# Weight maxima earlier in the token stage, their sharing moved from GpSimd to TensorE, and the weights split during the token stage

### What is the reference?

```python
x = x + tanh(g_xattn) * causal_attention(layernorm(x), ctx, ctx)      # 16 heads of 16
h = layernorm(x)
probs = softmax(h @ gate_w)                                           # (4096, 32)
w, sel = top_k(probs, 8); w = w / sum(w)
# for each expert e, over the tokens that chose it (at most 2048):
y_e = (silu(h @ w_gate[e]) * (h @ w_up[e])) @ w_down[e]
x = x + tanh(g_ffn) * sum_e w_e * y_e
```

### What was edited?

The sharing of the maxima over the partitions no longer is an all-reduce on GpSimd: TensorE transposes the 128x3 maxima, VectorE reduces them and puts them on a diagonal, and a matmul with ones spreads them again, all in step 20. The 24 maxima are taken in steps 8 to 19, two in each (before: two in every second step from 5 to 27). The scales are made in step 20 instead of 33. The splitting of the weights runs in steps 21 to 34, one piece in even and two in odd steps, 21 in all, and three pieces stay for after the loop (before: two each in steps 33 and 34, twenty after). Groups 1 and 2 are now routed within their own step, as group 0 was. In the expert stage ScalarE's queue issues the second tile's load of the first six pairs, which SyncE's queue issued before.

```diff
--- before.py
+++ after.py
@@ -13,7 +13,6 @@
 ALU = mybir.AluOpType
 ACT = mybir.ActivationFunctionType
 AX = mybir.AxisListType
-RMAX = bass.bass_isa.ReduceOp.max
 
 HEADS = 16
 TOP_K = 8
@@ -172,7 +171,8 @@
             stage = [sbuf(phase, f"stage{i}", [P, WPIECE * D], F32) for i in range(RINGW)]
             wmax24 = sbuf(phase, "wmax24", [P, 3 * NWP], F32)
             wmax = sbuf(phase, "wmax", [P, 3], F32)
-            wmax_all = sbuf(phase, "wmax_all", [P, 3], F32)
+            wtop = sbuf(phase, "wtop", [3, 1], F32)
+            wdiag = sbuf(phase, "wdiag", [3, 3], F32)
             inv2 = sbuf(phase, "inv2", [P, 3], F32)
 
             cnt = sbuf(phase, "cnt", [E, 1], I32)
@@ -196,6 +196,8 @@
             pos_ps = r_ps[:, 2 * E:4 * E].rearrange("p (t e) -> p t e", t=2)
             rank_ps = r_ps[:, 4 * E:6 * E].rearrange("p (t e) -> p t e", t=2)
             mkT_ps = r_ps[0:E, 6 * E:6 * E + P].bitcast(BF16)
+            wT_ps = turn[0:3, 0, :]
+            wmax_ps = turn[:, 1, 0:3]
             n_ps = r_ps[0:E, 0:1]
             s0_ps = r_ps[0:E, 1:2]
             rows_ps = o_ps[0:1, 0:NL]
@@ -217,8 +219,8 @@
                 "xn2_done", "xt2_done", "xTf_done", "xh_done", "xl_done", "lg_done"))
             pick_step, ex_done, mkT_done, mkT_copied, place_done, weigh_step, routed = (sem(n) for n in (
                 "pick_step", "ex_done", "mkT_done", "mkT_copied", "place_done", "weigh_step", "routed"))
-            wmax_step, wmax_done, wmax_shared, scale_step, hi_done, lo_done = (sem(n) for n in (
-                "wmax_step", "wmax_done", "wmax_shared", "scale_step", "hi_done", "lo_done"))
+            wmax_step, wmax_done, wmax_turned, wmax_top, wmax_shared, scale_step, hi_done, lo_done = (sem(n) for n in (
+                "wmax_step", "wmax_done", "wmax_turned", "wmax_top", "wmax_shared", "scale_step", "hi_done", "lo_done"))
             n_done, s0_done, sums_done, list_step = (sem(n) for n in ("n_done", "s0_done", "sums_done", "list_step"))
             lt_step = sem("lt_step")
             sc_set, cum_set, pad_set, v_set = sem("sc_set"), sem("cum_set"), sem("pad_set"), sem("v_set")
@@ -230,10 +232,13 @@
             PICK, WEIGH, NEWTON = 6, 10, 3
             LN_STEPS = 4 + 3 * NEWTON
             GROUP_OF = {2 * g + 3: g for g in range(NG)}
-            MAX_OF = {5 + 2 * i: range(2 * i, 2 * i + 2) for i in range(3 * NWP // 2)}
-            MAX_LAST, SHARED_AFTER, SCALES_AT = 27, 25, NT + 1
-            SPLIT_OF = {NT + 1: range(0, 2), NT + 2: range(2, 4)}
-            SPLIT_LAST = range(4, 3 * NWP)
+            EARLY = 3
+            MAX_OF = {8 + i: range(2 * i, 2 * i + 2) for i in range(3 * NWP // 2)}
+            MAX_LAST, SHARE_AT = 19, 20
+            SPLIT_AT = [k for k in range(SHARE_AT + 1, NT + 3) for i in range(1 + k % 2)]
+            SPLIT_OF = {k: range(SPLIT_AT.index(k), SPLIT_AT.index(k) + 1 + k % 2) for k in set(SPLIT_AT)}
+            SPLIT_LAST = range(len(SPLIT_AT), 3 * NWP)
+            assert MAX_OF[MAX_LAST][-1] == 3 * NWP - 1
 
             def has(j):
                 return 0 <= j < NT
@@ -448,30 +453,42 @@
                         g, late = GROUP_OF.get(k), GROUP_OF.get(k - 1)
                         if has(k - 1):
                             turn_exp(k - 1, 0)
-                        if g == 0:
-                            turn_x(0)
+                        early = g is not None and g < EARLY
+                        behind = late if late is not None and late >= EARLY else None
+                        if early:
+                            turn_x(g)
                         if has(k - 1):
                             turn_exp(k - 1, 1)
-                        if g == 0:
-                            gate(0)
+                        if early:
+                            gate(g)
                         if has(k - 1):
                             values(k - 1)
-                        if g == 0:
-                            turn_marks(0)
+                        if early:
+                            turn_marks(g)
                         if has(k + 1):
                             scores(k + 1)
-                        if g == 0:
-                            places(0)
-                        if late:
-                            turn_marks(late)
-                        if g:
+                        if early:
+                            places(g)
+                        if behind is not None:
+                            turn_marks(behind)
+                        if k == SHARE_AT:
+                            pe.wait_ge(wmax_done, 1)
+                            pe.wait_ge(xTf_done, turned_before(k + 2))
+                            pe.wait_ge(q_done, k + 2)
+                            pe.wait_ge(k_done, k + 2)
+                            nc.tensor.transpose(wT_ps, wmax[:, :], identf[:, :]).then_inc(wmax_turned, 1)
+                            pe.wait_ge(wmax_top, 2)
+                            nc.tensor.matmul(wmax_ps, onesf[0:3, :], wdiag[:, :], start=True, stop=True).then_inc(wmax_shared, 1)
+                            places(behind)
+                            pe.wait_ge(scale_step, 1)
+                        if g is not None and not early:
                             turn_x(g)
                         if has(k + 2):
                             turn_qk(k + 2)
-                        if g:
+                        if g is not None and not early:
                             gate(g)
-                        if late:
-                            places(late)
+                        if behind is not None and k != SHARE_AT:
+                            places(behind)
 
                     pe.wait_ge(weigh_step, WEIGH * NG)
                     for t in range(2):
@@ -586,37 +603,39 @@
                     act.wait_ge(v_set, 3)
                     for k in range(STEPS):
                         g, late = GROUP_OF.get(k), GROUP_OF.get(k - 1)
+                        early = g is not None and g < EARLY
+                        behind = late if late is not None and late >= EARLY else None
                         if has(k - 1):
                             turned_exp(k - 1, 0)
-                        if g == 0:
-                            features(0)
+                        if early:
+                            features(g)
                         if has(k - 1):
                             turned_exp(k - 1, 1)
                         if k == 2:
                             queries(3)
                             keys(3)
                             norm(4)
-                        if g == 0:
-                            high(0)
-                            high(1)
-                            gate_exps(0)
-                            marks(0)
+                        if early:
+                            high(2 * g)
+                            high(2 * g + 1)
+                            gate_exps(g)
+                            marks(g)
                         if has(k):
                             exps(k)
                         if k == 0:
                             norm(2)
-                        if g:
+                        if g is not None and not early:
                             features(g)
-                        if late:
-                            marks(late)
+                        if behind is not None:
+                            marks(behind)
                         if has(k):
                             spread_values(k)
                         if has(k + 2) and k != 1:
                             queries(k + 2)
                             keys(k + 2)
-                        if late:
-                            gate_exps(late)
-                        if g:
+                        if behind is not None:
+                            gate_exps(behind)
+                        if g is not None and not early:
                             high(2 * g)
                             high(2 * g + 1)
                         if has(k + 3) and k != 1:
@@ -781,9 +800,15 @@
                         nc.vector.tensor_reduce(wmax24[0:rows, i:i + 1], stage[b][0:rows, 0:n][:, None, :], AX.X, ALU.max,
                                                 apply_absolute_value=True).then_inc(wmax_step, 1)
 
+                    def share():
+                        dve.wait_ge(wmax_turned, 1)
+                        nc.vector.tensor_reduce(wtop[:, :], wT_ps, AX.X, ALU.max).then_inc(wmax_top, 1)
+                        dve.wait_ge(wmax_top, 1)
+                        nc.vector.tensor_scalar(wdiag[:, :], identf[0:3, 0:3], wtop[:, 0:1], None, ALU.mult).then_inc(wmax_top, 1)
+
                     def scales():
                         dve.wait_ge(wmax_shared, 1)
-                        nc.vector.tensor_scalar(pow2[:, :].bitcast(I32), wmax_all[:, :].bitcast(I32), 0x7F800000, None,
+                        nc.vector.tensor_scalar(pow2[:, :].bitcast(I32), wmax_ps.bitcast(I32), 0x7F800000, None,
```

(52 more changed lines are left out.)

### What did one profiled run look like?

One profiled execution on the slowest core, in us unless ns is written; L12 is line 12 of the kernel. 1 busy time (PEld: TensorE's weight loads), 2 busy tenths in 40 slices (PEclk: granted clock), 3 DMA queues, 4 the chain that ended last, 5 costly groups with the idle time before them and its releaser, 6 DMA issues.

```text
span 896.6 us, 26979 instructions
## 1 busy us (share of the span) xinstructions
PE 678.7 (76%) x7387; PEld 543.6 (61%) x7387; DVE 708.7 (79%) x2210; ACT 567.5 (63%) x1469; POOL 545.6 (61%) x587
## 2 busy tenths in 40 slices
PE   1778777866877742007999999999999999937676
PEld 1556655655766630006777878777887888725454
DVE  6789999999999867625888888888888888827676
ACT  4898878877888834524776777777777777710000
POOL 3054777777777757871777777677777677740000
PEclk9855555555555555557999999999999999969999
DMA  9646678766666326945777777777777777649997
GB/s 227 180 148 197 220 236 259 246 227 196 198 205 220 128 85 189 296 162 144 220 232 221 222 217 222 219 225 225 227 223 220 214 223 227 187 186 414 420 421 309
DMA packets 137741, 202.62 MB, mean 226 GB/s; under 512 B 50560, under 2 KB 114048, under 8 KB 133504
## 3 DMA queue, kind: packets, MB, share of 16 engines
q1 hardware_dynamic: 106880, 119.08, 45.7%
q0 software_dynamic: 26112, 77.63, 23.1%
q10 hardware_dynamic: 4608, 4.20, 1.3%
HBM read 114.07 MB, written 86.77 MB: 224 GB/s over the span
## 4 chain that ended last, share of the span: by engine, by line
PE 42%; DMA 8%; issue 2%; DVE 2%; ACT 1%; POOL 0%; DVEq 0%; SPq 0%; ACTq 0%; POOLq 0%
PE gu_ps L1073 19%; PE y_ps L1094 10%; DMA yl<-ytab 8%; PE xT_ps L1062 7%; PE hT_ps L1084 4%; PE y_ps L1120 2%; POOL ytab L1243 0%; DVE yb L1205 0%; DVE hf L1190 0%; DVE xT L1172 0%; DMA ytab<-yb,ids 0%; ACT hb L1142 0%; DMA xt<-xg 0%; ACT hT L1148 0%; DVEq L1190 0%
## 5 line engine op out<-in xcount | busy, mean ns | idle before, releaser
L1243 POOL DMA_INDIRECT ytab<-yb,ids x288 | 278.6, 967 | 115.0 <-issue 88.5
L988 POOL DMA_INDIRECT xg<-xrow,slots x256 | 258.0, 1008 | 118.2 <-issue 74.9
L1073 PE MATMUL gu_ps<-wgu,xT 128*128 x1728 | 191.9, 248 | 9.2 <-issue 2.3
L1073 PEld LDWEIGHTS gu_ps<-wgu,xT 128*128 128x128 f16 x1728 | 129.2, 97 | 68.9 <-issue 47.1
L1062 PE MATMUL xT_ps<-identh,xt 128*128 128x128 f16 x1152 | 88.7, 220 | 53.9 <-DMA xt<-xg 53.9
L536 ACT ACTIVATE pr<-sc,nmax 128x64 f32<-128x64 f32 x512 | 125.3, 338 | 0.9 <-DVE nmax L673 0.9
L1094 PE MATMUL y_ps<-wdn,hT 96*128 x864 | 118.2, 272 | 0.1
L1142 ACT ACTIVATE hb<-hf,wfac 128x192 f16<-128x192 f32 x144 | 65.5, 455 | 72.1 <-DVE hf L1190 72.1
L1062 PEld LDWEIGHTS xT_ps<-identh,xt 128*128 128x128 f16 x1152 | 74.9, 99 | 54.7 <-DMA xt<-xg 54.7
L1190 DVE SCALAR_TENSOR_TENSOR hf<-gu_ps,xt,sg 128x96 f32<-128x96 f32 x288 | 83.3, 314 | 22.2 <-issue 21.4
L1129 ACT ACTIVATE xT<-xT_ps 128x512 f16<-128x512 f16 x144 | 85.9, 597 | 23.3 <-PE xT_ps L1062 20.4
(11 more groups left out here) (176 smaller groups left out, 1068.7 us busy)
## 6 DMA issues: line engine op xcount, KB each, us to landing
xt<-xg SPq DMA_DIRECT2D x288, 152.0 KB
yl<-ytab SPq DMA_DIRECT2D x32, 1024.0 KB, 9.1
cdup<-in_ctx_dram SPq DMA_DIRECT2D x64, 128.0 KB
stage<-in_L_ffn_w_gate_dram SPq DMA_DIRECT2D x16, 384.0 KB, 5.0
stage<-in_L_ffn_w_up_dram SPq DMA_DIRECT2D x16, 384.0 KB, 5.2
stage<-in_L_ffn_w_down_dram SPq DMA_DIRECT2D x16, 384.0 KB, 5.7
xg<-zrow SPq DMA_DIRECT2D x32, 152.0 KB
ytab<-yb,ids POOLq DMA_INDIRECT x288
```

The lines of the kernel that those rows point to most:

```text
L988: nc.gpsimd.indirect_dma_start(xg, bass.IndirectOffsetOnAxis(ap=slots[b][:, j % 2, c:c + 1], axis=0), xrow[:, j % XR, :], None).then_inc(s ...
L1073: last = nc.tensor.matmul(gu_ps[b][:, t * GU:(t + 1) * GU], xT[b][:, t, src + half, :], wgu[:, part, half, bass.ds(at, GU)], start=(i == 0 ...
L1243: nc.gpsimd.indirect_dma_start(ytab_all, bass.IndirectOffsetOnAxis(ap=ids[q % RI][:, t:t + 1], axis=0), yb[r][:, t, :], None).then_inc(yb_ ...
```

### How long did it take before?

| | |
|---|---|
| median of 3 runs | 894.68 us (894.31 to 896.05) |
| profiled execution | 898.64 us, its span 896.6 us |
| TensorE busy | 678.7 us (76%) |
| VectorE busy | 708.7 us (79%) |
| ScalarE busy | 567.5 us (63%) |
| GpSimd busy | 545.6 us (61%) |
| granted TensorE clock, mean | 0.793 |

### What was predicted before the run?

GpSimd's backlog sets the expert stage's start; after the change the last slots come at 375 us and the last scatter ends 20.3 us later, at 395.5 instead of 401.5: -6 us, so 888.5 us, range 880 to 898.

### Faster or slower?

About level: a run takes 0.5% more time than it did.

The changed kernel takes 900.29 us (median of 6, 899.21 to 902.13), the kernel before beside it 896.15 us (median of 6, 894.31 to 897.76). The ratio is 1.005, with an interval of 1.0037 to 1.0063: slower by half a per cent, about 4 us. The two profiled executions, 900.32 and 898.64 us, stand only 1.7 us apart, because the one of before was a long one of its kind; differences between the two traces are therefore read stage by stage.

The account below looks back on a forecast made before the run.

Parts of the forecast that it names:

- GpSimd's scatters, and not the last slots, set the start of the expert stage before the change: Token stage: last group's slots ready at 343.3 us, its last scatter starts at 400.5 us, so GpSimd's backlog decides.
- The 8.3 us wait for the second group's slots goes away: Token stage, GpSimd: the change removes its 8.3 us wait for the second group's slots.
- About 6.3 us around the all-reduce go away: Token stage, GpSimd: the change removes a hole of about 6.3 us around the all-reduce.
- Spreading the second weight load helps the scatters: Token stage, GpSimd: the change spreads the second weight load, under which one scatter took 5.38 us.
- the scatter of 5.38 us: Token stage, GpSimd: one scatter that took 5.38 us under the second weight load, against 1.27 us each.
- The splits in the stage delay the last slots by 22 us: Token stage, VectorE: 18 more pieces split ahead of the last group's slots, 1.24 us each on average, all 22 us added.
- the other terms: Last slots: 3 us maxima round trip, 4 us routing waits, 3 us where both engines are full; 343 + 32 = 375 us.
- at most 8 us free per 100: Token stage: VectorE has at most 8 us free per 100, so all 22 us of splits count as added.
- GpSimd alone to end 15 to 20 us sooner: Token stage: with its two holes gone and the load spread, GpSimd by itself could end 15 to 20 us sooner.
- 3 us for the round trip of the sharing through TensorE: Token stage: the maxima's round trip through TensorE adds 3 us before the last slots.
- 4 us for routing two further groups within their step: Token stage: waits of the two further groups routed within their step add 4 us before the last slots.
- A second queue for the first rows of the expert stage is worth nothing certain: Expert stage: the second queue for its first rows gains nothing certain; the stage keeps its length.

### Why was the prediction wrong?

The forecast was 888.5 us (880 to 898), faster; the kernel became slower, 900.29 against 896.15 us, a ratio of 1.005 (1.0037 to 1.0063).

**The main cause is the pace of the weight maxima.** The kernel works on groups of two tiles. In the token stage GpSimd's scatters are the last to end, and they can't start before VectorE has made a group's slots. With two maxima in each of steps 8 to 19 instead of two in every second step, VectorE does 20.1 instead of 9.0 us of them between the slots of group 3 and of group 8. The slots of group 8 come at 233.9 instead of 218.6 us, and GpSimd, which never waited for slots from group 2 on before the change, waits for slots before groups 3, 4, 7 and 8 and starts group 8 11.4 us late. With every second maximum reading 4 columns instead of a whole piece and the rest of the change left in, the last scatter starts 9.1 us earlier and the kernel takes 891.87 us, 0.6% less than the kernel before (ratio 0.9924 to 0.9957). With the complete maxima at their old pace, and so the sharing at step 28 and 9 pieces split within the loop instead of 21, it takes 892.02 us, ratio 0.9943.

**The second cause is the early routing of groups 1 and 2.** Routed within its own step, a group makes VectorE wait for TensorE inside the step: from 50 to 100 us it waits 10.7 us for TensorE and is busy 36.7 us, with only group 0 routed so 5.6 and 40.5 us. TensorE's granted clock was 0.50 and 0.57 in these two stretches, and how much of the difference is the clock's isn't known. With groups 1 and 2 routed over two steps again, group 4's scatters start 4.4 us earlier and the kernel takes 895.67 us, no longer slower than before (ratio 0.9971 to 1.0004).

Point by point:

- *GpSimd's scatters, and not the last slots, set the start of the expert stage before the change.* Right, and it is still so after it, where the forecast expected the slots to set it.
- *The 8.3 us wait for the second group's slots goes away.* It went from before group 1 and came back as 10.9 us before group 3, since the groups behind weren't any earlier. The gain of that term was nothing.
- *About 6.3 us around the all-reduce go away.* Right. From group 8 to the last scatter the changed kernel is 9.1 us shorter; about 6.3 us of this are the all-reduce with the gap around it. Before the change GpSimd sat idle for 5.95 us without a releaser ahead of the all-reduce. The Trainium skill, GPSIMD Engine Reference, section "2.1 Instruction dispatch", puts the first call of a freshly loaded kernel at about 6 us of code loading that no instruction shows; with its 5.95 us the trace agrees.
- *Spreading the second weight load helps the scatters.* Right in its effect. With the splits put back at the end and all else kept, the last scatter starts 4.5 us later and the kernel takes 906.18 instead of 900.29 us. But the forecast put the scatter of 5.38 us down to the load, and it hardly was that. The changed kernel still has one of 4.42 us, at 375.25 us, while the DMA engines are 9% busy (last but one figure of the second line) and no weight load is left to issue. What runs beside it are VectorE's last three low halves (its part of the splitting of the weights):

```profile
375.18 3.66 DVE L835 SCALAR_TENSOR_TENSOR wdn<-stage,inv,wdn 96x1024 f16<-96x1024 f32 x3
```

```profile
375.25:379.67 4.42, 0.00 (x0) 0.00 (x0) 3.59 (x3) 0.00 (x0) 4.42 (x1) 0.50 0.09 35
```

- *The splits in the stage delay the last slots by 22 us, to 375 us with the other terms, and that sets the end.* Wrong in both. The last slots came at 362.5 us, and GpSimd took them up 21.3 us later; from group 9 on it never waited for slots. The added work was real: ahead of the last slots VectorE made 22.8 us of low halves instead of 2.2. But with the splits put back at the end the last slots came only 8.2 us earlier. The forecast let VectorE have at most 8 us free per 100, from the stretch of 100 to 200 us, where it was busy 92.1 us. Where the splits went it had more. Busy time from 240 to 340 us before and after, VectorE's the third:

```profile
240.00:340.00 100.00, 66.91 (x741) 55.37 (x741) 83.06 (x289) 70.55 (x226) 71.51 (x76) 0.53 0.47 157
```

```profile
240.00:340.00 100.00, 72.94 (x841) 60.84 (x840) 90.30 (x295) 93.42 (x291) 76.46 (x78) 0.52 0.64 203
```

- *The step that failed.* The forecast took GpSimd alone to end 15 to 20 us sooner, and then took the whole stage as one sum that ends at the last slots, where 34 us of backlog stand. GpSimd's last scatter started 2.3 us later instead, as it waited 22.6 us for slots before groups 3, 4, 7 and 8. The forecast has no term for this: the faster maxima stand in it at nothing, and it never asked how much backlog there was at each group. Before the change it was 2.8 us at group 3, 2.0 us at group 4 and 4.7 us at group 8, and ten more maxima, 11 us, were put between the slots of group 3 and of group 8. That the number of maxima stays the same says nothing: their place decided. The forecast's 3 us for the round trip of the sharing through TensorE was small too: it is 4.8 us of VectorE's time and likewise fell where no backlog stood. Moved behind the slots of group 8, it took 4.7 us off that group's wait and gave 4.0 us back at the next, and the kernel took 901.73 us. The 4 us for routing two further groups within their step were about right in size (the last slots come 4.7 us earlier without it).
- *A second queue for the first rows of the expert stage is worth nothing certain.* As far as it shows, right. TensorE's first transpose comes 6.9 us after the last scatter's start, and 8.0 us with all loads on SyncE's queue; ScalarE's first copy comes after 9.9 and 9.1 us, since ScalarE issues six loads first. The Trainium skill, DMA: Bandwidth & Descriptors, section "Issuing engines are not separate DMA queues", says that a second issuing engine saves only the time of issuing; what this case shows agrees: 1.1 us won on TensorE, 0.8 us lost on ScalarE. With all loads on SyncE's queue the kernel took 900.14 us instead of 900.29, ratio 1.0029 against 1.005, with overlapping intervals.

What stays open: the effects of the maxima and of the early routing (8.4 and 4.6 us alone) need not add up, as both work through the same waits, and the two weren't taken back together. Of the 4.1 us between the medians the two traces place 2.3 us ahead of the last scatter; the rest is within what executions of one kernel differ by.

### What carries over to other kernels?

Where one engine makes work and another uses it up, list for every item when it is ready and when it is taken: the difference is the backlog, and work added to the maker is free only where the backlog is larger than it. The last item says nothing of the first ones: here 34 us of backlog at the end stood beside 2 us at group 4. The sharing, 4.8 us of VectorE's time, was free at step 28 and not at step 20, and a wait taken from the front of the line is only won if the items behind it come earlier too.

### What did the runs show of the hardware?

The kernel with the all-reduce also loses time at its very start. GpSimd's timeline of the kernel before and, below, of the changed kernel, whose program has no all-reduce:

```profile
10.02 0.28 POOL L932 TENSOR_SCALAR_AFFINE_SELECT identf<-identf 128x128 f32<-128x128 f32 x1 [9.02 <-issue]
```

```profile
1.26 0.28 POOL L960 TENSOR_SCALAR_AFFINE_SELECT identf<-identf 128x128 f32<-128x128 f32 x1 [0.24 <-POOL identf L958]
```

This instruction, which follows the one that fills the same tile, waits 9.0 us without a releaser before, and 0.24 us after; TensorE's first transpose, which needs its result, starts at 10.35 and 8.36 us, and the first scatter at 51.42 and 48.41 us. All seven traces of kernels without the all-reduce have their first scatter at 48.4 us. That the all-reduce is the reason wasn't tried by itself.

Most scatters of 128 rows take 0.96 us on GpSimd, one starting every 1.26 us, also from 150 to 200 us in the changed kernel, where the DMA engines are 87% busy. Later in the token stage single ones take 1.2 to 1.9 us, and in each trace one takes 4.4 to 5.4 us.

The long one goes with VectorE's low halves rather than with the loads. In all eight traces it starts while VectorE makes low halves back to back, and ends 0.8 us after the last of them. In the kernel before, for the scatter of 357.59 to 362.97 us:

```profile
356.76 5.36 DVE L807 SCALAR_TENSOR_TENSOR wgu<-stage,inv,wgu 128x384 f16<-128x384 f32 x10
```

The DMA engines were 78 to 87% busy during the three that took 5.4 us, and 9% during the five of 4.4 us. Of the 13 scatters above 1.2 us in the kernel before, 10 ran beside low halves, of the other 243 only 14. No run took VectorE's part away by itself.
